# The code products of a one-hot placement, moved from VectorE to GpSimd, in a routed two-expert feed-forward kernel

## The chip, the cores and the metric

The kernel runs on 1 core of one Trainium2 chip. The metric is the device time of one execution in microseconds. Before the change it is 546.73 us, the median of 3 runs (546.14 to 547.59). The profile shown is of one execution.

## The reference, cut to what matters

A block of a state-space mixer with a layer norm, then a feed-forward of 8 experts of which each token takes the best two, then another layer norm. There are 8 x 512 = 4096 tokens of 256 numbers; the experts are 256 -> 1024 -> 256.

```python
x = _layernorm(x + attn(x))                       # scan over time, then a 256 x 256 projection
probs = softmax(einsum('nc,ec->ne', xf, router_w))
top_w, top_i = top_k(probs, 2)
top_w = top_w / sum(top_w)
comb = einsum('nk,nke->ne', top_w, one_hot(top_i, 8))
h = gelu(einsum('nc,ech->enh', xf, w1), approximate=False)
y = einsum('enh,ehc->enc', h, w2)
x = _layernorm(x + einsum('ne,enc->nc', comb, y))
```

## The kernel before, in words

The kernel has four stages. **First**, for each of 8 chunks of 512 tokens, it transposes, scans, projects, adds and normalises, and keeps the router's 8 logits of each token; GpSimd (`halves`, L437 to L451) splits the normalised rows into two f16 halves, two casts (L444) and two two-input subtractions (L449) a chunk. VectorE's `choose` (L805 to L825) finds each token's two experts for two chunks at a time.

**Second** comes routing. Only the two chosen experts are computed, so each of the 8192 (token, choice) pairs gets a slot in tiles of 256 slots that belong to one expert each. There are NJ = 39 tiles, that is NQ = 78 columns of P = 128 slots. VectorE works out each pair's slot and splits it into a row (slot & 127, `slr`) and a column (slot >> 7, `slj`), L878 to L894. The inverse map, from slot to token, is made with TensorE: for each group of 128 pairs, a 128 x 128 one-hot of the rows is multiplied with a 128 x 78 one-hot of the columns whose ones carry the token's code (`code`, f16, made by GpSimd at L426 to L432), and all 64 products are summed in `bank[0]`. The pairs go in NPART = 4 parts of NH = 16 groups. For each part VectorE makes `col1h[h]`, a comparison of `iota_r` with `slj` (L905), multiplies it in place with `code` (L907), and makes `row1h[h]`, a comparison with `slr` (L908). TensorE waits for the part (L577) and makes its 16 matmuls (L579).

Then VectorE, in this order and in order of its queue: the table of each tile's expert (L911 to L916), the first low half of a weight (`split_low(0, 0)`, L920), and, after a wait for `place_done` (L925), ten short operations that decode the sum into index columns (L927 to L940). The seventh of these, L935, releases `route_ready`, on which GpSimd (L496), SyncE (L385) and ScalarE (L735) wait.

**Third**, for each tile in use GpSimd gathers token rows by indirect DMA (L467), SyncE transposes them by DMA (L382), TensorE makes three f16 matmuls for each product of the first and of the second weight (L596 to L598, L615 to L617), ScalarE applies gelu (L719) and the pair's weight (L728), VectorE splits the result (L958, L960), and GpSimd scatters it with an addition (L490). Within the first tiles ScalarE and VectorE also split the experts' weights (L698, L920). **Fourth**, the last norm goes chunk by chunk.

GpSimd's queue around the change, in order: `halves` of the first seven chunks, the iota of `iota_r` (L456), `halves(B - 1)`, the wait for the stores of the halves (L495), the wait for `route_ready` (L496), the gathers. The order of each engine's work is written out by hand, and engines meet by semaphores alone. `link` (L766) makes VectorE wait for its own last instruction. `arena` holds the one-hots; the name `arena` in a row can be any of its buffers.

Of the kernel before, what the change touches and what calls it, by code (L numbers as in the profile page):

```python
# [26 lines left out]
ALU = mybir.AluOpType  # L27
# [3 lines left out]
P = 128  # L31
# [44 lines left out]
def build(nc, x, a, b, w_out, b_out, router_w, w1, w2, out, xh_rows, xs_rows, w_rows):  # L76
    B, S, D = x.shape
    E, _, H = w1.shape
    N = B * S
    NT = N // P  # L80
# [7 lines left out]
    NQ = NJ * SUB  # L88
    LAST = 5
    NPART = 4  # L90
    NH = NT * K // NPART
# [15 lines left out]
    with ExitStack() as ctx:  # L107
        def sb(name, shape, dt):
            return ctx.enter_context(nc.sbuf_tensor(name, shape, dt))

        def sem(name):
            return ctx.enter_context(nc.semaphore(name))
# [4 lines left out]
        def carve(home, cursor, shape, dt=F32):  # L117
            words = 1
            for d in shape:
                words *= d  # L120
            words = words if dt in (F32, I32, U32) else words // 2
            v = home[:, cursor[0]:cursor[0] + words]
            cursor[0] += words
            assert cursor[0] <= home.shape[-1], (cursor, home.shape)
            v = v if dt == F32 else v.bitcast(dt)
            names = "abcd"[:len(shape)]
            return v.rearrange(f"p ({' '.join(names)}) -> p {' '.join(names)}", **dict(zip(names, shape)))
# [20 lines left out]
        code = sb("code", [P, NPART, NH], F16)  # L148
# [33 lines left out]
        iota_r = carve(arena, at, [P, NH], F16)  # L182
        row1h = [carve(arena, at, [P, NH], F16) for _ in range(NPART)]
        col1h = [carve(arena, at, [NQ, NH], F16) for _ in range(NPART)]
# [37 lines left out]
        def rt(name, shape=(P, NT), dt=F32):  # L222
            return sb(name, list(shape), dt)
# [6 lines left out]
        slr, slj = rt("slr", (P, NT * K), F16), rt("slj", (P, NT * K), F16)  # L230
# [50 lines left out]
        exp_done = sem("exp_done")  # L281
        both_ready = sem("both_ready")
        rank_done = sem("rank_done")
        onehot_ready = sem("onehot_ready")
        place_done = sem("place_done")
        route_ready = sem("route_ready")
        tables_ready = sem("tables_ready")
# [107 lines left out]
        def _(pool):  # L395
# [41 lines left out]
            def halves(c):  # L437

                pool.wait_ge(norm_done, FT * (c + 1))
                if c >= HR:  # L440
                    pool.wait_ge(xh_stored[c % HR], 16 * (c // HR))
                for h in range(2):
                    t = slice(2 * h, 2 * h + 2)
                    last = nc.gpsimd.tensor_copy(xhl[c % HR][:, t, 0:D], xs[c % SR][:, t, :])  # L444
                last.then_inc(hi_done, 1)
                pool.wait_ge(hi_done, c + 1)
                for h in range(2):
                    t = slice(2 * h, 2 * h + 2)
                    last = nc.gpsimd.tensor_tensor(xhl[c % HR][:, t, D:2 * D], xs[c % SR][:, t, :],  # L449
                                                   xhl[c % HR][:, t, 0:D], ALU.subtract)  # L450
                last.then_inc(lo_done, 1)  # L451
# [5 lines left out]
                           ).then_inc(consts_made, 1)  # L457
            halves(B - 1)

            def column(kind, j, q):  # L460
                return bass.IndirectOffsetOnAxis(ap=idx[:, kind, j * SUB + q:j * SUB + q + 1], axis=0)

            def gather(j, u, half):
                if j >= 2:
                    pool.wait_ge(xgT_ready[u], 32 * half)
                for q in range(SUB):
                    nc.gpsimd.indirect_dma_start(  # L467
                        out=xg[u][:, q, :], out_offset=None, in_=xh_rows, in_offset=column(0, j, q)
                        ).then_inc(xg_loaded[u], 16)

            def gather_w(j, u, half):
                if j == 0:
                    pool.wait_ge(w_stored, 16 * K)
                if j >= 2:
                    pool.wait_ge(ys_ready, SUB * (j - 1))
                for q in range(SUB):
                    nc.gpsimd.indirect_dma_start(  # L477
                        out=wsl[u][:, q:q + 1], out_offset=None, in_=w_rows, in_offset=column(1, j, q)
                        ).then_inc(wsl_loaded[u], 16)

            def scatter(j, u, half):
                if j == 0:
                    for r in range(SR):
                        pool.wait_ge(xs_stored[r], 16 * (B // SR))
                    pool.wait_ge(dump_ready, 16)
                if j >= 1:
                    pool.wait_ge(y_added, 32 * j)
                pool.wait_ge(ys_ready, SUB * (j + 1))
                for q in range(SUB):
                    nc.gpsimd.indirect_dma_start(  # L490
                        out=xs_rows, out_offset=column(2, j, q),
                        in_=ys[u][:, q, :], in_offset=None, compute_op=ALU.add).then_inc(y_added, 16)
# [17 lines left out]
        def _(pe):  # L510
# [63 lines left out]
            pe.matmul(ranks, ones16[:, :], flat(incl), start=False, stop=True).then_inc(rank_done, 1)  # L574

            for h in range(NPART):
                pe.wait_ge(onehot_ready, h + 1)  # L577
                for n in range(NH):
                    last = pe.matmul(bank[0][:, 0:NQ], row1h[h][:, :, n], col1h[h][:, :, n],  # L579
                                     start=(h == 0 and n == 0), stop=(h == NPART - 1 and n == NH - 1))  # L580
# [182 lines left out]
        def _(dve):  # L763
            step = [0]

            def link(ins):  # L766
                step[0] += 1
                ins.then_inc(dve_step, 1)
                dve.wait_ge(dve_step, step[0])
# [131 lines left out]
            def over(v, n):  # L901
                return v.unsqueeze(1).to_broadcast([P, n, NH])

            for h in range(NPART):
                link(dve.tensor_tensor(col1h[h], iota_r[:, 0:NQ, :], over(slj[:, h * NH:(h + 1) * NH], NQ),  # L905
                                       ALU.is_equal))
                dve.tensor_tensor(col1h[h], col1h[h], over(code[:, h, :], NQ), ALU.mult)  # L907
                dve.tensor_tensor(row1h[h], iota_r, over(slr[:, h * NH:(h + 1) * NH], P), ALU.is_equal  # L908
                                  ).then_inc(onehot_ready, 1)

            link(dve.tensor_tensor(endt[:, :], base[:, :], nt[:, :], ALU.add))  # L911
            dve.tensor_scalar(used[:, :], endt[0:1, E - 1:E], float(NJ - LAST), None, ALU.max)
# [113 lines left out]
```

## Time and profile before

| what | value |
|---|---|
| median of 3 runs | 546.73 us |
| profiled execution | 546.1 us |
| its span, first to last instruction | 544.0 us |
| mean granted clock of TensorE | 0.924 of full speed |
| PE busy | 457.2 us (84%) |
| DVE busy | 308.7 us (57%) |
| POOL busy | 324.0 us (60%) |
| ACT busy | 242.1 us (45%) |

PE is TensorE's matmuls and PEld its weight loads, DVE is VectorE, ACT ScalarE, POOL GpSimd, SPq and POOLq the queues of SyncE and GpSimd. Start times count from the start of the span. The time of the profiled execution is 2.1 us longer than its span; that part lies around the span. An instruction's recorded time begins when the engine takes it up and can hold time in which it is kept waiting inside the engine; on DVE one instruction can start some 0.08 us before the last one's record ends.

### The profile page before, as it was taken

The numbers are of one execution on the slowest core, as the hardware profiler recorded it, in microseconds if no ns is written. First come the engines' busy times: TensorE is split into PE (matmuls) and PEld (weight loads), VectorE is DVE, ScalarE is ACT, GpSimd is POOL, SyncE is SP. The second block draws the span as 40 slices with busy tenths as digits, with TensorE's granted clock in tenths as the row PEclk, the third lists the DMA queues.
The fourth block names the chain that finished last, engine by engine and source line by source line (L and its number), as shares of the span: only waits on it lengthen the run. The fifth ranks groups of instructions, "written<-read, shape, count | busy, mean of one in ns | idle before, by whom it ended". The sixth has DMA issues, their size and how long they took to land.

```text
span 544.0 us, 12366 instructions
## 1 busy us (share of the span) xinstructions
PE 457.2 (84%) x3861; PEld 409.5 (75%) x3862; DVE 308.7 (57%) x650; ACT 242.1 (45%) x376; POOL 324.0 (60%) x285
## 2 busy tenths in 40 slices
PE   4998943529998998999999999999999999999100
PEld 4997942418887877888888888888888888888100
DVE  2589879918998863553454355355345435533083
ACT  3565778618665732332432333333233233332064
POOL 4045460162688887677667677667767767755333
PEclk9998985559999999999999999999999999999755
DMA  8989975063234444454354445346345444531494
GB/s 299 334 289 404 405 280 193 9 91 59 31 51 77 78 74 80 69 86 64 72 81 74 77 75 80 69 73 88 61 75 87 67 77 71 85 62 22 77 384 198
DMA packets 75033, 67.01 MB, mean 123 GB/s; under 512 B 47608, under 2 KB 65536, under 8 KB 75008
## 3 DMA queue, kind: packets, MB, share of 16 engines
q1 hardware_dynamic: 56352, 43.04, 26.0%
q0 software_dynamic: 16128, 18.93, 23.1%
q10 hardware_dynamic: 2528, 4.73, 2.4%
q8 instruction: 14, 0.23, 0.2%
q14 instruction: 11, 0.09, 0.1%
HBM read 34.91 MB, written 22.32 MB: 105 GB/s over the span
## 4 chain that ended last, share of the span: by engine, by line
PE 68%; DVE 8%; DMA 7%; ACT 5%; issue 4%; POOL 4%; SPq 1%; ACTq 1%; POOLq 0%; DVEq 0%
PE pool L617 10%; PE pool L615 10%; PE pool L616 10%; PE bank L596 5%; PE bank L597 5%; PE bank L598 5%; PE pool L596 5%; PE pool L597 5%; PE pool L598 5%; DMA arena<-xh_rows,idx 2%; PE pool L536 2%; ACT wbuf L752 2%; DMA arena<-arena 2%; PE pool L531 2%; POOL xs_rows L490 2%
## 5 line engine op out<-in xcount | busy, mean ns | idle before, releaser
L490 POOL DMA_INDIRECT xs_rows<-arena,idx x72 | 120.4, 1673 | 79.8 <-ACT arena L728 61.0
L958 DVE TENSOR_SCALAR arena<-arena,hs 128x512 f16<-128x512 f32 x144 | 70.4, 489 | 169.1 <-ACT arena L719 166.0
L615 PE MATMUL pool<-wbuf,arena 128*128 x576 | 157.0, 273 | 1.1 <-issue 1.1
L616 PE MATMUL pool<-wbuf,arena 128*128 x576 | 157.0, 273 | 0.0
L617 PE MATMUL pool<-wbuf,arena 128*128 x576 | 157.0, 273 | 0.0
L960 DVE SCALAR_TENSOR_TENSOR arena<-arena,hs 128x512 f16<-128x512 f32 x144 | 108.2, 752 | 5.1
L467 POOL DMA_INDIRECT arena<-xh_rows,idx x72 | 73.9, 1027 | 47.8 <-issue 44.7
L596 PE MATMUL bank<-arena,wbuf 128*128 128x256 f16 x288 | 79.6, 276 | 21.6 <-DMA arena<-arena 20.6
L477 POOL DMA_INDIRECT wsl<-w_rows,idx x72 | 84.0, 1167 | 22.8 <-issue 21.0
L728 ACT ACTIVATE arena<-pool,wsl 128x256 f32<-128x256 f32 x72 | 30.3, 471 | 145.6 <-PE pool L617 145.6
L597 PE MATMUL bank<-arena,wbuf 128*128 128x256 f16 x288 | 79.5, 276 | 0.0
L598 PE MATMUL bank<-arena,wbuf 128*128 128x256 f16 x288 | 79.5, 276 | 0.0
L598 PE MATMUL pool<-arena,wbuf 128*128 128x256 f16 x288 | 78.5, 273 | 0.0
L596 PE MATMUL pool<-arena,wbuf 128*128 128x256 f16 x288 | 78.5, 273 | 0.0
L597 PE MATMUL pool<-arena,wbuf 128*128 128x256 f16 x288 | 78.5, 273 | 0.0
L719 ACT ACTIVATE arena<-bank,unz 128x512 f32<-128x512 f32 x72 | 49.4, 687 | 52.4 <-PE bank L598 52.4
L719 ACT ACTIVATE arena<-pool,unz 128x512 f32<-128x512 f32 x72 | 49.5, 687 | 43.7 <-PE pool L598 43.0
L615 PEld LDWEIGHTS pool<-wbuf,arena 128*128 128x128 f16 x576 | 56.4, 98 | 7.9 <-issue 1.4
L616 PEld LDWEIGHTS pool<-wbuf,arena 128*128 128x128 f16 x576 | 56.4, 98 | 6.6
L617 PEld LDWEIGHTS pool<-wbuf,arena 128*128 128x128 f16 x576 | 56.4, 98 | 6.5
L596 PEld LDWEIGHTS bank<-arena,wbuf 128*128 x288 | 28.5, 99 | 26.6 <-issue 22.9
L920 DVE SCALAR_TENSOR_TENSOR wbuf<-wbuf,ws 128x2048 f16<-128x2048 f32 x16 | 37.0, 2345 | 2.7 <-ACT wbuf L698 2.5
(155 smaller groups left out, 591.7 us busy)
## 6 DMA issues: line engine op xcount, KB each, us to landing
wbuf<-L_ffn_w SPq DMA_DIRECT2D x16, 1024.0 KB, 8.4
arena<-L_attn_x SPq DMA_DIRECT2D x8, 512.0 KB, 4.9
xh_rows<-wbuf SPq DMA_DIRECT2D x8, 512.0 KB, 5.1
wbuf<-xs_rows ACTq DMA_DIRECT2D x8, 512.0 KB, 6.8
out<-wbuf SPq DMA_DIRECT2D x8, 512.0 KB, 2.7
xs_rows<-arena SPq DMA_DIRECT2D x4, 512.0 KB, 7.5
xs_rows<-wbuf SPq DMA_DIRECT2D x4, 512.0 KB, 7.9
arena<-xh_rows,idx POOLq DMA_INDIRECT x72, 2.8
```

The costliest lines, as they stand in the source:

```text
L467: nc.gpsimd.indirect_dma_start(out=xg[u][:, q, :], out_offset=None, in_=xh_rows, in_offset=column(0, j, q)).then_inc(xg_loaded[u], 16)
L477: nc.gpsimd.indirect_dma_start(out=wsl[u][:, q:q + 1], out_offset=None, in_=w_rows, in_offset=column(1, j, q)).then_inc(wsl_loaded[u], 16)
L490: nc.gpsimd.indirect_dma_start(out=xs_rows, out_offset=column(2, j, q), in_=ys[u][:, q, :], in_offset=None, compute_op=ALU.add).then_inc(y ...
L596: pe.matmul(o, w_hi, x_hi, start=(dc == 0), stop=False)
L597: pe.matmul(o, w_hi, x_lo, start=False, stop=False)
L598: last = pe.matmul(o, w_lo, x_hi, start=False, stop=(dc == DC - 1))
L615: pe.matmul(o, hh[u][:, hc, c], w_hi, start=(hc == 0), stop=False)
L616: pe.matmul(o, hh[u][:, hc, c], w_lo, start=False, stop=False)
L617: last = pe.matmul(o, hl[u][:, hc, c], w_hi, start=False, stop=(hc == HC - 1))
L719: act.activation(g[:, q, :], bank[q][:, :], ACT.Gelu, scale=unz[:, 0:1]).then_inc(gelu_done, 1)
L958: dve.tensor_scalar(hi, g[:, q, :], hs[:, 0:1], None, ALU.mult).then_inc(hh_done, 1)
L960: dve.scalar_tensor_tensor(out=lo, in0=g[:, q, :], scalar=hs[:, 0:1], in1=hi, op0=ALU.mult, op1=ALU.subtract).then_inc(h_ready, 1)
```

## The change

GpSimd multiplies `col1h[h]` with the codes, part by part, behind `halves(B - 1)` and ahead of its waits for the gathers. VectorE makes the two comparisons of each part, without the wait for its own first one. A column part is handed from VectorE to GpSimd by `col_found` and from GpSimd to TensorE by `col_ready`; TensorE waits for `row_ready` and `col_ready`.

```diff
-        onehot_ready = sem("onehot_ready")
+        col_found = sem("col_found")
+        col_ready = sem("col_ready")
+        row_ready = sem("row_ready")
...
             halves(B - 1)
 
+            for h in range(NPART):
+                pool.wait_ge(col_found, h + 1)
+                nc.gpsimd.tensor_tensor(col1h[h], col1h[h], code[:, h, :].unsqueeze(1).to_broadcast([P, NQ, NH]),
+                                        ALU.mult).then_inc(col_ready, 1)
...
             for h in range(NPART):
-                pe.wait_ge(onehot_ready, h + 1)
+                pe.wait_ge(row_ready, h + 1)
+                pe.wait_ge(col_ready, h + 1)
...
             for h in range(NPART):
-                link(dve.tensor_tensor(col1h[h], iota_r[:, 0:NQ, :], over(slj[:, h * NH:(h + 1) * NH], NQ),
-                                       ALU.is_equal))
-                dve.tensor_tensor(col1h[h], col1h[h], over(code[:, h, :], NQ), ALU.mult)
+                dve.tensor_tensor(col1h[h], iota_r[:, 0:NQ, :], over(slj[:, h * NH:(h + 1) * NH], NQ),
+                                  ALU.is_equal).then_inc(col_found, 1)
                 dve.tensor_tensor(row1h[h], iota_r, over(slr[:, h * NH:(h + 1) * NH], P), ALU.is_equal
-                                  ).then_inc(onehot_ready, 1)
+                                  ).then_inc(row_ready, 1)
```

## Rows read from the trace of the kernel before

**Rows 1.** The chain of waits, 88 to 119 us: start us, us, what.
```profile
89.60 0.81 DVE arena L907
90.41 1.14 DVE arena L908
91.55 0.73 DVE arena L905
...
100.98 2.26 DVE wbuf L920
103.24 0.16 DVE va L927
...
104.34 0.25 DVE idx L935
...
118.65 0.39 PE bank L596
```

**Rows 2.** Timelines of DVE, PE (its last part alone in the second row) and POOL.
```profile
88.76 0.81 DVE L905 TENSOR_TENSOR arena<-arena,slj 128x1248 f16<-128x1248 f16 x1
...
91.46 0.80 DVE L905 TENSOR_TENSOR arena<-arena,slj 128x1248 f16<-128x1248 f16 x1
...
99.55 0.16 DVE L911 TENSOR_TENSOR endt<-base,nt 128x8 f32<-128x8 f32 x1
...
91.61 10.70 PE L579 MATMUL bank<-arena 128*128 128x78 f16 x64 [7.56 <-DVE arena L908]
99.69 2.61 PE L579 MATMUL bank<-arena 128*128 128x78 f16 x16
...
106.34 1.20 POOL L467 DMA_INDIRECT arena<-xh_rows,idx  x1 [24.00 <-issue]
```

**Rows 3.** Windows: us, busy time by engine, PEclk, DMA share, GB/s.
```profile
88.80:99.60 10.80, 7.75 (x48) 6.72 (x48) 10.66 (x13) 10.35 (x11) 0.00 (x0) 0.50 0.37 126
103.00:118.60 15.60, 0.00 (x0) 0.00 (x0) 6.64 (x24) 3.29 (x2) 7.50 (x6) 0.50 0.46 62
```

**Rows 4.** Groups by shape: two of the DVE steps of a part, then operations of POOL.
```profile
L908 DVE TENSOR_TENSOR arena<-arena,slr 128x2048 f16<-128x2048 f16 x4 | 4.9, 1217 | 0.0
L907 DVE TENSOR_TENSOR arena<-arena,code 128x1248 f16<-128x1248 f16 x4 | 3.2, 808 | 0.1
...
L505 POOL TENSOR_SCALAR wbuf<-wbuf,mv,rstd 128x256 f32<-128x256 f32 x8 | 9.8, 1225 | 16.0 <-DVE shift L991 16.0
L449 POOL TENSOR_TENSOR wbuf<-wbuf 128x512 f16<-128x512 f32 x8 | 9.1, 1156 | 0.3
L444 POOL CAST wbuf<-wbuf 128x512 f16<-128x512 f32 x8 | 4.7, 614 | 11.6 <-ACT wbuf L654 11.6
```

**Rows 5.** Timeline of DVE, `choose` at 64 us, before POOL starts its casts.
```profile
64.15 0.23 DVE L817 TENSOR_TENSOR desk<-rev,k 128x64 f16<-128x64 f32 x1
```

**Rows 6.** Timeline of DVE and of POOL, the same steps at 79 us.
```profile
78.97 0.53 DVE L817 TENSOR_TENSOR desk<-rev,k 128x64 f16<-128x64 f32 x1
...
80.09 0.22 DVE L821 TENSOR_REDUCE k<-desk 128x8 f32<-128x64 f32 x1
80.35 0.96 DVE L822 TENSOR_TENSOR desk<-rev,k 128x64 f16<-128x64 f32 x1
...
80.07 2.27 POOL L449 TENSOR_TENSOR wbuf<-wbuf 128x512 f16<-128x512 f32 x2
```

**Rows 7.** Timeline of DVE and of POOL where POOL starts during a two-input DVE step.
```profile
157.19 2.34 DVE L920 SCALAR_TENSOR_TENSOR wbuf<-wbuf,ws 128x2048 f16<-128x2048 f32 x1
...
159.45 2.34 DVE L920 SCALAR_TENSOR_TENSOR wbuf<-wbuf,ws 128x2048 f16<-128x2048 f32 x1
...
156.54 1.02 POOL L477 DMA_INDIRECT wsl<-w_rows,idx  x1 [0.30 <-issue]
157.87 2.51 POOL L477 DMA_INDIRECT wsl<-w_rows,idx  x1 [0.30 <-issue]
```

## The prediction

> **What bounds the kernel now.** I read the chain of waits first, cut to the time of the routing. From 88.76 us to the first index column that is done, 104.59, the chain is VectorE without a gap: four times L905, L907, L908, then the expert table, a weight's low half (L920), and the decoding [rows 1]. After that come a gather, a transpose by DMA, and the first expert matmul at 118.65. Everything behind it hangs on that first matmul, so a microsecond on this chain is a microsecond of the time.
>
> The timeline shows who else is near. TensorE's 64 matmuls run from 91.61 to 102.31, and the last 16 take 2.61 us after the last one-hots [rows 2]. They end 0.9 us before L927 at 103.2: L920 covers them [rows 1]. The granted clock is 0.50 throughout this time, the 1.2 GHz level [rows 3]; TensorE stood idle before it, and it stands idle again from 103 to 118.6. GpSimd is idle for 24.0 us up to its first gather [rows 2], so the product lands on an engine with nothing else to do. The question is whether that engine can work while VectorE does.
>
> **VectorE's side.** L907 leaves, and so does the wait on L905. A part now starts every 2.70 us (L905 starts at 88.76 and at 91.46 [rows 2]). Without L907, L905 costs 0.73 (its piece of the chain where nothing waits on it, 91.55) and L908 1.13 to 1.14 [rows 1]: 1.86 us a part, with both long steps queued back to back. Saved: 4 x 0.84 = 3.4 us of VectorE.
>
> **GpSimd's side.** No row has its product on 128x1248 f16. The nearest is its two-input subtraction on 128x512, f32 in and f16 out, 1.156 us [rows 4], 2.26 ns an element. For 1248 elements that is **2.82 us**; four make 11.3 us against the 3.2 us that L907 took. From below, its one-input cast, 0.614 us for 512 [rows 4], gives 1.50 us. From above, the dearest elementwise row, L505, 1.225 us for 256 [rows 4], gives 5.97 us. I take 2.82: same operation class, same number of inputs.
>
> The Trainium skill, GPSIMD Engine Reference, section 4.1 Engine selection, calls a two-input elementwise step about twice slower on GpSimd than on VectorE. Taken on L907's 0.81 us that is an estimate of 1.62 us, and the sum below would be +3.5 instead of +8.3. The trace disagrees for f16: 2.26 ns an element against VectorE's 0.65 is 3.5 times [rows 4].
>
> **Do the two overlap?** Alone, VectorE's L817 takes 0.23 us on 64 elements [rows 5]. Under GpSimd's casts it takes 0.53, and L822, a like step, takes 0.96 and ends at 81.31, which is 0.08 after the first of GpSimd's two subtractions ends (80.07 + 1.16 = 81.23) [rows 4, 6]. L821, with one input, is not touched: 0.22. So a VectorE step with two SBUF inputs waits until GpSimd's current step is over, not in proportion. The reverse stands at 157.87: an indirect DMA that GpSimd generates takes 2.51 us instead of 1.02 and ends at 160.38, that is 0.85 after L920 (157.19 to 159.53) [rows 7]. It was let in although the next L920 was already queued, from 159.45. So they exclude each other in both directions, and the one that waits gets the next turn.
>
> The Trainium skill, SBUF — State Buffer, section Who interferes with whom, has the same as a rule: a VectorE instruction with two SBUF inputs and a GpSimd instruction that reads SBUF take an exclusive lock for the whole instruction. By it the two streams add up, as in the sum; without it the sum would be +0.5 (below). The page does not say who is next when both wait.
>
> All eight comparisons of the new loop have two inputs in SBUF (`iota_r` and `slj` or `slr`), as has L911 behind them.
>
> **The sum, in turns.** L905 of part 0 runs 88.76 to 89.57, L908 is queued at once and holds to 90.7. GpSimd, woken at about 89.65, has waited longer than the next L905 (queued at 90.6), so its product goes from 90.7 to 93.6, then L905 and L908 of part 1, then the next product, and so on. Four rounds of 1.86 + 2.82 = 18.7 us, and about 0.1 for each of four returns (the 0.08 above): 19.1 against 10.8 before (4 x 2.70, 88.76 to 99.55 where L911 is taken up [rows 2]). That is **+8.3 us**. The last product ends at 107.9. L911 waits for it, and the old tail of 3.6 us (99.6 to 103.2, L911 to L920) puts L927 at 111.5 instead of 103.2. TensorE's last 16 matmuls, 107.9 + 0.14 + 2.61 = 110.6, are still covered.
>
> **What costs nothing, and why.** The new waits on TensorE hold back only the matmuls and, behind them, the second weight's sum, which VectorE reads after decoding. GpSimd's waits stand in front of the gathers, which wait for L935 anyway, now near 112.8; its queue is free at 107.9, a cover of nearly 5 us. The three semaphores cost a hand-over each, some 0.1 us, behind the turns. No DMA is moved. The clock stays at its lower level either way.
>
> 546.1 (profiled execution; span 544.0) + 8.3 = 554.4. The median of the runs shown stands 0.6 above the profiled one, so for a median **555.0 us**. A measurement of this kernel tells about 0.3% (1.6 us) from no change.
>
> **Rivals.**
>
> *VectorE keeps its turn* (0.17). If back-to-back VectorE steps pass the port on among themselves, the eight comparisons end at 96.2, and the four products follow, 11.3 us, with one L920 (2.3) let in between: 109.8, then 0.14 + 2.61 of TensorE's last part, L927 at 112.6. +9.4, **556.1**. Against it: GpSimd was let in between two queued L920 [rows 7].
>
> *Only VectorE is held* (0.07). GpSimd's product runs during L908, only L905 waits. A part then takes 0.8 + 0.1 + 2.8 = 3.7; L911 at 103.6; +4.0, **550.7**. For it: no row has an elementwise step of GpSimd waiting; rows 7 are of descriptor generation.
>
> *No exclusion at f16* (0.08), the rival on the other side: same time or a little less. The long f16 steps read at half the bytes, and perhaps the port suffices. Then the products chain from 89.65 at 2.82 each, the last ends at 100.9, TensorE at 103.7; VectorE is free at 99.8. L927 moves by +0.5: **547.2**. It decides if L905 and L908 keep their 0.80 and 1.22 us while GpSimd works. Should the product be cheap as well (1.50), TensorE becomes the bound: it starts 0.84 earlier and needs its 10.70 us, ends at 101.5, and L927 gains at most 1.6 us, 0.29%. This is the best that the change can do, and why I leave nearly nothing for faster. Against it: rows 6, where L822's 64 elements are held for a whole step of GpSimd.
>
> *The product is cheap, in turns* (0.06): 1.50 us, 4 x (1.86 + 1.50) + 0.4 = 13.8; +3.0, **549.7**. *It is dear* (0.09): above 3.7 us, up to 5.97, where it is 4 x 3.15 = 12.6 more: over 558.5, up to 567.6. For either: this shape, with a broadcast input of 16-element runs, is not in the trace. The skill's factor of two, named above, lies near the cheap end: 550.2 by the estimate of 1.62 us.
>
> **How the numbers follow.** Turns with 2.82 us: 0.53, 555.0; its own range, 553.5 to 556.5, is for the returns (0 to 0.2 each) and the product's 2.6 to 3.0. The range 550.4 to 558.5 takes in turns, VectorE first and one side held (0.77), and a little of the cheap and dear products (0.03). Left out: no exclusion (0.08) and the rest (0.12). Slower by over 0.3%: 0.53 + 0.17 + 0.07 + 0.06 + 0.09 = 0.92, less 0.01 for a mixture that hides more: 0.91. Within 0.3%: 0.08. Faster: 0.01.
>
> **What would show it.** In the changed kernel: four products on GpSimd of 2.8 us (longer in their records if they wait there); L905 or L908 of parts 1 to 3 recorded at 3 us and more instead of 0.80 or 1.22, ended 0.1 to 1 us behind a product; the stretch from the first L905 to L911 19 us instead of 10.8; L927's counterpart at about 111.5; the first expert matmul at 127 instead of 118.65, and nothing changed after it. I am wrong if the comparisons keep their durations beside a product, if the products take clearly more or less than 2.8 us of GpSimd, if L927 is released by TensorE and not by VectorE's own order, or if the delay at L927 and that of the end differ by over 1 us.

## The result and the profile after

| | before | changed |
|---|---|---|
| median | 547.13 us (7 runs, 546.14 to 549.22) | 553.17 us (7 runs, 549.86 to 555.32) |
| span of the profiled execution | 544.0 us | 551.0 us |
| granted clock, mean | 0.924 | 0.913 |

The medians are 6.0 us apart. The ratio is taken from all runs and is 1.0103, that is +5.6 us, with a 95% interval of 1.007 to 1.0136 (+3.8 to +7.4). The forecast was +8.3 us, 555.0, range 550.4 to 558.5.

The timeline of VectorE of the changed kernel, with the one of GpSimd behind it (L913 is the column comparison, L915 the row comparison, L918 the first step of the expert table, L934 the first of the decoding, L464 the moved product):

```profile
88.63 0.81 DVE L913 TENSOR_TENSOR arena<-arena,slj 128x1248 f16<-128x1248 f16 x1
89.36 1.22 DVE L915 TENSOR_TENSOR arena<-arena,slr 128x2048 f16<-128x2048 f16 x1
90.49 3.16 DVE L913 TENSOR_TENSOR arena<-arena,slj 128x1248 f16<-128x1248 f16 x1
93.57 1.21 DVE L915 TENSOR_TENSOR arena<-arena,slr 128x2048 f16<-128x2048 f16 x1
94.70 3.16 DVE L913 TENSOR_TENSOR arena<-arena,slj 128x1248 f16<-128x1248 f16 x1
...
103.13 2.50 DVE L918 TENSOR_TENSOR endt<-base,nt 128x8 f32<-128x8 f32 x1
...
109.10 0.22 DVE L934 TENSOR_SCALAR va<-bank 128x78 int32<-128x78 int32 x1
```

```profile
89.52 3.46 POOL L464 TENSOR_TENSOR arena<-arena,code 128x1248 f16<-128x1248 f16 x1 [7.32 <-DVE arena L913]
93.73 3.47 POOL L464 TENSOR_TENSOR arena<-arena,code 128x1248 f16<-128x1248 f16 x1 [0.74 <-DVE arena L913]
...
102.16 3.46 POOL L464 TENSOR_TENSOR arena<-arena,code 128x1248 f16<-128x1248 f16 x1 [0.74 <-DVE arena L913]
```

The same step, 128x1248, is recorded at 0.81 us once and at 3.15 to 3.16 three times. Each of the long ones ends 0.67 us behind the end of a product: the first product ends at 92.98, the first long L913 at 93.65, and between them lies most of its own 0.80. The product is recorded at 3.46, but it began at 89.52, while L915 held until 90.58: 1.06 us of it is waiting, 2.40 is the step. That is the turn-taking that the forecast assumed, in the order that it assumed: comparison, comparison, product. A part starts every 4.21 us (94.70 after 90.49), where it was 2.70 [rows 2]. L918 on 8 columns, recorded at 0.16 before [rows 2], takes 2.50 and ends with the last product (105.63 and 105.62).

Chain of waits and TensorE's timeline of the changed kernel:

```profile
90.58 3.07 DVE arena L913
93.65 1.14 DVE arena L915
94.78 3.08 DVE arena L913
...
103.21 2.44 DVE endt L918
...
106.91 2.26 DVE wbuf L927
109.17 0.16 DVE va L934
...
124.75 0.39 PE bank L604
```

```profile
93.13 2.54 PE L587 MATMUL bank<-arena 128*128 128x78 f16 x16 [9.22 <-POOL arena L464]
...
105.76 2.58 PE L587 MATMUL bank<-arena 128*128 128x78 f16 x16 [1.65 <-POOL arena L464]
```

The chain is VectorE's still, and the time sits in the pieces of 3.07 us and 2.44 us, all charged to VectorE although what holds them is GpSimd. TensorE's last part ends at 108.34, 0.8 before the decoding, covered by the low half L927 as before. From the first comparison to the decoding it is 20.47 us against 14.41 (+6.06); to the first expert matmul 36.12 against 29.89 (+6.2; 124.75 - 88.63 and 118.65 - 88.76). The span grew by 7.0 us, and 0.9 of it lies behind the first expert matmul (426.25 against 425.35 us). In the thirteen profiles of this study that stretch took between 424.3 and 427.4 us, in no order that the edits explain. A single span therefore tells nothing of 1 or 2 us; below, positions are read in the traces, and times from many runs.

### The profile page after: what moved, and what is told of

Same layout as the page of the kernel before. It is cut to its first block, busy times and chain, and to the rows that moved or that the text cites. A ratio compares the mean times of both kernels' runs of the same rounds, so it can differ in the third digit from the quotient of the medians.

```text
span 551.0 us, 12370 instructions
## 1 busy us (share of the span) xinstructions
PE 456.6 (83%) x3861; PEld 407.8 (74%) x3862; DVE 316.8 (58%) x646; ACT 241.7 (44%) x376; POOL 335.9 (61%) x289
## 4 chain that ended last, share of the span: by engine, by line
PE 69%; DVE 9%; DMA 7%; POOL 5%; issue 4%; ACT 4%; SPq 1%; ACTq 0%; POOLq 0%; DVEq 0%
PE pool L623 10%; PE pool L625 10%; PE pool L624 10%; PE bank L604 5%; PE bank L606 5%; PE bank L605 5%; PE pool L606 5%; PE pool L604 5%; PE pool L605 5%; PE pool L543 3%; PE pool L538 2%; DMA arena<-xh_rows,idx 2%; POOL xs_rows L497 2%; ACT wbuf L760 2%; DMA arena<-arena 2%
## 5 line engine op out<-in xcount | busy, mean ns | idle before, releaser
L604 PE MATMUL bank<-arena,wbuf 128*128 128x256 f16 x288 | 80.5, 280 | 19.7 <-DMA arena<-arena 18.8
L474 POOL DMA_INDIRECT arena<-xh_rows,idx x72 | 76.2, 1059 | 30.3 <-issue 28.0
L484 POOL DMA_INDIRECT wsl<-w_rows,idx x72 | 80.4, 1116 | 23.1 <-issue 21.3
L605 PE MATMUL bank<-arena,wbuf 128*128 128x256 f16 x288 | 80.5, 279 | 0.0
L606 PE MATMUL bank<-arena,wbuf 128*128 128x256 f16 x288 | 80.5, 279 | 0.0
L927 DVE SCALAR_TENSOR_TENSOR wbuf<-wbuf,ws 128x2048 f16<-128x2048 f32 x16 | 37.0, 2345 | 2.6 <-ACT wbuf L706 2.5
```

The lines of the kernel that those rows point to most:

```text
L474: nc.gpsimd.indirect_dma_start(out=xg[u][:, q, :], out_offset=None, in_=xh_rows, in_offset=column(0, j, q)).then_inc(xg_loaded[u], 16)
L484: nc.gpsimd.indirect_dma_start(out=wsl[u][:, q:q + 1], out_offset=None, in_=w_rows, in_offset=column(1, j, q)).then_inc(wsl_loaded[u], 16)
L604: pe.matmul(o, w_hi, x_hi, start=(dc == 0), stop=False)
L605: pe.matmul(o, w_hi, x_lo, start=False, stop=False)
L606: last = pe.matmul(o, w_lo, x_hi, start=False, stop=(dc == DC - 1))
```

## The experiments

Times are medians beside runs of the kernel before on the same chip. The ratios with their intervals are taken from all runs and differ from those of the medians by up to 0.8 us. "Decoding" is the start of the first decoding step, "first matmul" that of the first expert matmul, both counted from the first comparison; before: 14.41 and 29.89 us.

**1. All products behind all comparisons.**

```diff
             for h in range(NPART):
+                pool.wait_ge(row_ready, NPART)
                 pool.wait_ge(col_found, h + 1)
```

> The changed kernel, but GpSimd starts its four products only when all eight comparisons are done. Theory (exclusive turns; a product needs 2.35 to 2.40 us and the other 1.06 us of its 3.46 us record is waiting for L915): the comparisons are 0.80 and 1.22 us, all eight end at about 96.1 us, a product that nobody holds up is recorded at 2.4 us; with one low half of a weight (2.33 us) let in between, the first decoding step comes at about 110.6 us, some 554.5 us in all. Rival one (both engines slow each other in proportion, the product really costs 3.46 us): products stay near 3.46 us alone, and the decoding comes at about 114. Rival two (hand-overs by semaphore are the cost): with one hand-over in place of four the time falls by 3 us or more against the changed kernel, to about 550.

Measured: 555.32 against 547.02, ratio 1.0152 (1.0117 to 1.0187); decoding at 22.89. GpSimd's timeline for the first and the third product, then VectorE's:

```profile
97.36 2.55 POOL L465 TENSOR_TENSOR arena<-arena,code 128x1248 f16<-128x1248 f16 x1 [14.02 <-DVE arena L916]
102.64 4.74 POOL L465 TENSOR_TENSOR arena<-arena,code 128x1248 f16<-128x1248 f16 x1
```

```profile
91.63 0.80 DVE L914 TENSOR_TENSOR arena<-arena,slj 128x1248 f16<-128x1248 f16 x1
92.35 1.22 DVE L916 TENSOR_TENSOR arena<-arena,slr 128x2048 f16<-128x2048 f16 x1
...
97.46 2.78 DVE L921 TENSOR_TENSOR past<-iota_j,endt 1x312 f32<-1x312 f32 x1
...
100.77 1.95 DVE L924 TENSOR_SCALAR expert<-expf 1x39 int32<-1x39 f32 x1
102.64 2.33 DVE L928 SCALAR_TENSOR_TENSOR wbuf<-wbuf,ws 128x2048 f16<-128x2048 f32 x1
```

The comparisons alone are 0.80 and 1.22 us; a product that nobody holds is 2.55, not 3.46: rival one (proportional slowing) falls. The third product meets the low half L928 (2.33) and is recorded at 4.74, its own 2.4 and the other's 2.33. With one hand-over in place of four the time does not fall, it rises by 2 us: rival two falls, and experiment 2, which keeps all four hand-overs and loses the 6 us, says the same. The order of experiment 1 is also what the forecast called "VectorE keeps its turn", +9.4 there, +8.3 here. The expected decoding of about 110.6 us came out at 112.66, since the first comparison began 1.1 us later in this run than in the changed kernel, and the products with the low half took 12.5 us (97.36 to 109.89), not 11.9.

**2. One input of each comparison in PSUM.** Rows and columns are packed as f16 pairs, copied once, and read from there. Nothing is computed otherwise.

```diff
...
+            link(dve.tensor_scalar(slrj_p.bitcast(I32), slrj[:, :].bitcast(I32), 0x7FFFFFFF, None, ALU.bitwise_and))
...
-                dve.tensor_tensor(col1h[h], iota_r[:, 0:NQ, :], over(slj[:, h * NH:(h + 1) * NH], NQ),
+                dve.tensor_tensor(col1h[h], iota_r[:, 0:NQ, :], over(slj_p[:, h * NH:(h + 1) * NH], NQ),
                                   ALU.is_equal).then_inc(col_found, 1)
-                dve.tensor_tensor(row1h[h], iota_r, over(slr[:, h * NH:(h + 1) * NH], P), ALU.is_equal
+                dve.tensor_tensor(row1h[h], iota_r, over(slr_p[:, h * NH:(h + 1) * NH], P), ALU.is_equal
```

> The changed kernel, but the tokens' rows and columns (the second input of the comparisons) are copied into PSUM first, packed as f16 pairs by one more step of about 0.2 us, and the comparisons read them there: each has one input in SBUF. Theory (a comparison is held only because both inputs are in SBUF): the comparisons keep about 0.8 and 1.2 us beside a product (up to 1.3 and 2.1 if an input in PSUM makes them slower), the products take 2.4 us each one behind the other, from 89.9 to 99.6 us, and TensorE ends near 102.3: between 1 us faster and 0.5 us slower than before, 546 to 547.6 us; up to 3 us slower if the comparisons are at half speed. Rival one (GpSimd and VectorE share SBUF's bandwidth): comparisons of 2 to 3 us again, 551 us or more. Rival two (hand-overs): as the changed kernel, 553.

Measured: 547.75 against 547.02, ratio 1.0009 (0.9991 to 1.0027): the 6 us are gone. Groups of the stretch 88 to 101 us, by shape:

```profile
L467 POOL TENSOR_TENSOR arena<-arena,code 128x1248 f16<-128x1248 f16 x4 | 10.2, 2578 | 7.6 <-DVE arena L917 7.6
...
L919 DVE TENSOR_TENSOR arena<-arena,bank 128x2048 f16<-128x2048 f16 x4 | 4.9, 1215 | 0.0
L917 DVE TENSOR_TENSOR arena<-arena,bank 128x1248 f16<-128x1248 f16 x4 | 3.2, 800 | 0.1
L924 DVE TENSOR_TENSOR past<-iota_j,endt 1x312 f32<-1x312 f32 x1 | 2.7, 2741 | 0.0
```

The same eight comparisons keep 0.80 and 1.22 us while GpSimd works through its four products without a gap, 89.72 to 99.89. L924 and L922 of the expert table still have both inputs in SBUF, and they are still held (2.74 and 1.15 us). So it is the second SBUF input, not the amount of work beside it: L922 reads 8 columns and is held, the comparisons read up to 2048 and are not. Decoding starts at 14.28, where 13.9 would do: VectorE gets to it late, through these two.

**3. Two of the four products on GpSimd** (ON_POOL is 2; VectorE makes the others as before).

```diff
-            for h in range(NPART):
+            for h in range(ON_POOL):
                 pool.wait_ge(col_found, h + 1)
...
```

> Only the products of parts 0 and 1 are made by GpSimd, those of parts 2 and 3 by VectorE as before. Theory (each moved product costs the time by which it holds VectorE, 2.35 us, less the 0.84 us of VectorE that it saves): parts 0 and 1 start 4.21 us apart, parts 2 and 3 2.70, so L911's counterpart comes 3.0 us later than before, at about 102.6, and the time is about 550.1 us. Rival (a loss that comes once, at the last product, where VectorE waits with the expert table): most of the 6 us is gone, 547 to 548 us, or all of it stays.

Measured: 549.18 against 547.02, +2.2 us of the medians; ratio 1.0054 (1.0032 to 1.0077), that is +3.0 us (1.8 to 4.2). The stretch to the expert table is 13.83 us in the trace, 10.79 before and 14.50 plus a hold of 2.34 in the changed kernel: +3.04, as expected. The loss comes with each product, about 1.5 us apiece.

**4. The wait that went, by itself.** The product stays on VectorE, behind the row comparison.

```diff
...
+                pe.wait_ge(row_found, h + 1)
                 pe.wait_ge(onehot_ready, h + 1)
...
-                link(dve.tensor_tensor(col1h[h], iota_r[:, 0:NQ, :], over(slj[:, h * NH:(h + 1) * NH], NQ),
-                                       ALU.is_equal))
-                dve.tensor_tensor(col1h[h], col1h[h], over(code[:, h, :], NQ), ALU.mult)
+                dve.tensor_tensor(col1h[h], iota_r[:, 0:NQ, :], over(slj[:, h * NH:(h + 1) * NH], NQ),
+                                  ALU.is_equal).then_inc(col_found, 1)
                 dve.tensor_tensor(row1h[h], iota_r, over(slr[:, h * NH:(h + 1) * NH], P), ALU.is_equal
+                                  ).then_inc(row_found, 1)
+                dve.wait_ge(col_found, h + 1)
+                dve.tensor_tensor(col1h[h], col1h[h], over(code[:, h, :], NQ), ALU.mult
                                   ).then_inc(onehot_ready, 1)
```

> The kernel before, with the product on VectorE behind the row comparison instead of between the two, so that VectorE's wait for its own column comparison is met when it comes. It measures the other part of the change, the wait that went. Theory: 0.11 us a part (0.84 against 0.73 us), 0.45 us in all: the first decoding step at 102.7 instead of 103.17, about 546.7 us against 547.1, not to be told from no change by the time alone. Rival: the wait costs nothing, and the step stays at 103.17.

Measured: 547.21 against 547.02, 1.001 (0.9986 to 1.0034). Decoding at 13.92, 0.49 earlier: the wait is worth what was expected there. The first matmul came at 30.02, so the gain did not arrive.

**5. The product in halves.** As experiment 2, each product cut in two.

```diff
+                for q in range(2):
+                    some = col1h[h][:, q * NJ:(q + 1) * NJ, :]
+                    last = nc.gpsimd.tensor_tensor(some, some, code[:, h, :].unsqueeze(1).to_broadcast([P, NJ, NH]),
+                                                   ALU.mult)
+                last.then_inc(col_ready, 1)
```

> As the kernel with the comparisons' second input in PSUM, but each product of GpSimd is cut into two of 128x624. It sizes the term that was priced too high: a product alone was recorded at 2.55 to 2.60 us, not 2.82. Theory (a fixed part per instruction: a line through 1.156 us for 512 elements and 2.55 for 1248 has 0.19 us fixed and 1.89 ns an element, so that a price in proportion to 512 elements overstates): the halves are recorded at 1.37 us, and eight take 10.6 to 11 us in place of 10.17. Rival (no fixed part, f16 inputs are cheaper than the f32 ones of the subtraction): the halves take 1.28 us and eight take 10.2.

Measured, groups of GpSimd up to 99 us (a single execution, 550.34, too few to judge the time):

```profile
L469 POOL TENSOR_TENSOR arena<-arena,code 128x624 f16<-128x624 f16 x6 | 8.1, 1379 | 7.6 <-DVE arena L920 7.6
```

1.38 us a half, against 1.37 from the line with a fixed part: 0.19 us and 1.89 ns an element, drawn through 512 f32 elements [rows 4] and 1248 f16 ones, meets the 624 between them. The f16 sizes alone, 624 and 1248, give nearly the same line (0.21 and 1.88). Pricing 1248 elements in proportion to 512 counted the fixed part 2.4 times. The last two halves met VectorE's steps and were recorded at 1.62 and 3.56 us, the latter held for the whole of the low half. Most of the late decoding, at 16.82, comes from that wait of 2.2 us. The cut has its part in it: the first six halves took 8.03 us, which makes 10.7 for eight against 10.17 for four products, and VectorE, held by shorter steps, comes to the low half sooner (10.49 us after the first comparison, 12.02 in experiment 2), ahead of the last half.

**6 to 8. The low half behind the decoding**, in the kernels of experiments 2, 4 and before.

```diff
-            split_low(0, 0)
             dve.wait_ge(place_done, 1)
...
+            split_low(0, 0)
             split_low(1, 0)
```

> The comparisons' second input in PSUM, products on GpSimd, and VectorE's first low half of a weight (2.33 us) moved behind the decoding, ahead of the second. Theory: decoding no longer waits for VectorE but for TensorE, whose last part starts when the last product ends: stage start + 11.2 + 2.6, that is 13.9 us after the first comparison instead of 14.4 in the kernel before, 0.3 to 0.5 us faster than before and not to be told by the time, 546.5. Rival: the low half was not on the chain there either, and moving it delays the first expert matmul; then the first expert matmul comes later by up to 2.3 us.

> The product stays on VectorE, behind the row comparison (no met wait of its own), and the first low half of a weight is moved behind the decoding. Theory: TensorE's 64 matmuls are then the bound, 10.2 us from 91.3: decoding starts 13.1 us after the first comparison instead of 14.4, a gain of 1.3 us, about 545.7 against 547.0, at the edge of what the time can tell; the best that the change could have given. Rival: the moved step comes into the way of the first expert tile, and the gain is not passed on.

> The kernel before with only the first low half of a weight moved behind the decoding. Theory: decoding starts when TensorE is done, 0.6 to 0.7 us earlier (13.7 us after the first comparison instead of 14.4): 546.4. Rival: no change of the first expert matmul, since the moved step is in the way later.

| kernel | decoding | second gather, us | first matmul | median (before 546.71) | ratio (95%) |
|---|---|---|---|---|---|
| 6: experiment 2 + low half | 13.83 | 3.03 | 29.85 | 547.97 | 1.0026 (1.0012 to 1.0041) |
| 7: experiment 4 + low half | 13.15 | 3.04 | 29.33 | 547.15 | 1.0000 (0.9979 to 1.0021) |
| 8: before + low half | 13.55 | 3.04 | 29.87 | 547.30 | 1.0006 (0.9986 to 1.0026) |

The decoding came as early as expected in all three, bound by TensorE. The expected gains in time did not come: 7 and 8 cannot be told from before, and 6, where 546.5 was expected, is slower by 1.3 us. Number 7, VectorE and GpSimd:

```profile
103.36 0.24 DVE L931 TENSOR_SCALAR va<-bank 128x78 int32<-128x78 int32 x1 [1.41 <-PE bank L582]
...
107.91 4.61 DVE L925 SCALAR_TENSOR_TENSOR wbuf<-wbuf,ws 128x2048 f16<-128x2048 f32 x2
```

```profile
106.56 1.20 POOL L469 DMA_INDIRECT arena<-xh_rows,idx  x1 [23.03 <-issue]
108.07 3.04 POOL L469 DMA_INDIRECT arena<-xh_rows,idx  x1 [0.31 <-issue]
```

The moved step starts at 107.91, the second gather of the first tile at 108.07, and the gather's generation is held to the end of it: 3.04 us instead of 0.98. The first matmul waits for that gather. The hold goes one way only, though. The first low half ends near 110.2, the gather at 111.11, in the middle of the second low half, and the two low halves together take 4.61 us, as much as when nothing runs beside them (2.33 each). VectorE is not held by the gather.

**9. Both low halves behind the first tile's gathers**, in the kernel of number 7.

```diff
+            dve.wait_ge(xg_loaded[0], 16 * SUB)
             split_low(0, 0)
             split_low(1, 0)
```

> As the kernel with the product behind the row comparison and the first low half moved behind the decoding, but both low halves also wait until the first tile's two gathers have landed. Where the low half came at once, it ran beside the second gather's generation, whose record was 3.04 us instead of 0.97, and the gain of 1.26 us at the decoding was gone at the first expert matmul. Theory (the same exclusion, VectorE's two-input step against GpSimd's gather): the second gather is 0.97 us again, the decoding stays at 13.15 us after the first comparison, the first expert matmul comes 28.7 to 29.0 us after it instead of 29.33 (29.89 in the kernel before), and the time is 0.5 to 1.2 us under that of before, about 546. Rival (the stretch from gather to matmul varies by itself or hangs on the store of the weights): the second gather is short again, but the first matmul stays near 29.5 to 30.

Measured: 544.45 against 546.48, ratio **0.9958 (0.9941 to 0.9975)**, 2.0 us faster. GpSimd's timeline:

```profile
106.06 1.20 POOL L469 DMA_INDIRECT arena<-xh_rows,idx  x1 [22.76 <-issue]
107.57 0.98 POOL L469 DMA_INDIRECT arena<-xh_rows,idx  x1 [0.30 <-issue]
108.85 0.95 POOL L469 DMA_INDIRECT arena<-xh_rows,idx  x1 [0.30 <-issue]
110.11 0.95 POOL L469 DMA_INDIRECT arena<-xh_rows,idx  x1 [0.30 <-issue]
```

All four gathers of token rows for the first two tiles are free; the third took 2.48 us in the kernel before. What the low halves hold now are the two gathers behind these, of the pairs' weights (L479, 2.72 and 1.96 us), and the first matmul does not wait for those: it starts at 118.40, the second of them ends at 119.12. Decoding at 13.14, first matmul at 28.67, 1.22 earlier than before. From the start of the second gather to the first matmul it is 10.83 us, in number 7 it was 11.47; 10 and 11 below show the same against 6 and 8 (10.51 against 11.31, 10.89 against 11.62). So the late low halves give back 0.6 to 0.8 us at the first matmul, less than the 2.06 us by which the gather was held. The place of the first matmul is the expected one. The time is not: 2.0 us by the medians and 2.3 by the ratio (1.4 to 3.2), where 0.5 to 1.2 was expected. Where the rest comes from, behind the first matmul, was not traced.

**10 and 11. The same with GpSimd's product and PSUM, and on the kernel before alone.**

```diff
-            split_low(0, 0)
             dve.wait_ge(place_done, 1)
...
+            dve.wait_ge(xg_loaded[0], 16 * SUB)
+            split_low(0, 0)
             split_low(1, 0)
```

> The change's own product on GpSimd, with everything that stood in its way taken away: comparisons with their second input in PSUM, both low halves behind the first tile's gathers. It asks whether moving the product can pay at all here. Theory: decoding starts when TensorE is done, 13.8 us after the first comparison, because GpSimd's four products take 10.2 us in a row; that is 0.7 us later than in the kernel where the product stayed behind the row comparison (13.14), so the time is about 545.2, between that kernel (544.45) and before (546.5). Rival: the gain of that kernel came from the late low halves alone, and where the product is made does not matter: the same time as there.

> The kernel before, with only the two low halves put behind the first tile's gathers. Theory: the decoding starts 13.5 us after the first comparison (14.41 before), no gather of the first two tiles is held up (0.95 to 0.98 us each; before, the third took 2.48), and the first expert matmul comes 28.9 to 29.2 us after the first comparison instead of 29.89: 0.7 to 1.5 us faster than before, about 545.3, some 0.5 us slower than with the product behind the row comparison. Rival: the whole gain of 2 us needs both.

With GpSimd's product: 546.41 against 547.07, 0.9988 (0.9968 to 1.0009), decoding 13.83, first matmul 29.04. On the kernel before: 545.91 against 547.07, 0.9974 (0.9955 to 0.9993), decoding 13.58, first matmul 29.16. The positions in the trace are the expected ones to 0.1 us. The times are not: about 545.2 and 545.3 were expected, number 10 cannot be told from before, and number 11 gains 1.2 us by the medians (1.4 by the ratio). The intervals of 9, 10 and 11 overlap, so that the product behind the row comparison adds anything in time to the late low halves is likely, not shown. With everything out of its way, the moved product still leaves the decoding 0.7 us later than the product that stayed: 13.83 against 13.14.

## Why the prediction was right, and where it was off

- **What bounds**: right. A delay of 6.06 us at the decoding came out as 6.2 at the first expert matmul and 6.0 between the medians.
- **VectorE's side**: right. 1.86 us a part once nothing waits; the wait that went was 0.12 of each 0.84 saved (experiment 4).
- **Exclusion, both ways, in turns**: right for the elementwise steps, including who is next. It held for f16 steps of 1248 and 2048 elements: the products waited for L915, and L913 for the products. Experiment 2 shows its cause, experiment 1 excludes proportional sharing, and experiments 1 and 5 show it again at other steps.
- **What the gather was taken to show**: misread, with luck. The gather of [rows 7] was held by an L920 and then ran 0.85 us into the next one, but that next L920 is recorded at 2.34 us, its usual duration: nothing held it, as nothing held any of the sixteen L920 of that profile (2.33 to 2.35 us). The row shows that VectorE holds a gather, not a turn that GpSimd takes from VectorE, and number 7 shows the same (4.61 us for two low halves). That a waiting elementwise step of GpSimd does get such a turn was a guess from this row, and only the changed kernel shows it.
- **The rivals of exclusion**: "only VectorE is held" and "no exclusion at f16" fall on the products' 1.06 us of waiting and L913's 3.16.
- **The price of the product**: the mis-sized term. Taken as 2.82 us in proportion to 512 elements and with 0.1 for each return; measured 2.55 alone, and 4.21 - 1.86 = 2.35 us of VectorE's time when in turns, probably because GpSimd starts up while it waits. 4 x (2.92 - 2.35) = 2.3 us of the 8.3: +6.0, as measured. A line through two sizes would have given it, but the trace of before had the subtraction in one size only, and the forecast set the fixed part to nothing without a reason. By its own sign, products that take clearly less than 2.8 us, this term was wrong.
- **The range**: the measured 553.17 us lies 0.3 below the forecast's own range for turns, 553.5 to 556.5, since that range began at a product of 2.6 us. It lies inside 550.4 to 558.5 because the range was widened downwards for a rival, only VectorE held, that is not what happened.
- **What costs nothing**: right. TensorE's last part stayed covered, and the gathers found GpSimd idle for 6.66 us.
- **The change can gain at most 1.6 us**: nothing contradicts it. The limit of TensorE's 64 matmuls was met in number 7 (decoding 1.26 us earlier) without the change.

The Trainium skill's factor of two for such a step on GpSimd (GPSIMD Engine Reference, section 4.1 Engine selection) is not borne out here: 2.55 against 0.81 us is 3.1 times. Its rule of the exclusive lock (SBUF — State Buffer, section Who interferes with whom) is, for the elementwise steps: 3.16 against 0.81 us. The same section infers of `tensor_tensor` that it leaves the generation of descriptors alone. The step beside the gather of number 7 is a `scalar_tensor_tensor`, also with two SBUF inputs, and there the generation took 3.04 us against 0.98; no row shown here has a `tensor_tensor` beside a gather.

## What to carry to other kernels

An idle GpSimd is no help for a two-input elementwise step if VectorE is working on two SBUF inputs at the same time: the two add up, and the slower engine does the step at 3 times the price. Before moving such a step, look for short VectorE records that grow beside GpSimd's, price the step with a fixed part and a slope, and see whether the other side can read one input from PSUM. A long two-input VectorE step with slack should stand where GpSimd generates no gather that someone waits for: here that alone gave 1.2 us (number 11), while the product's better place on VectorE gave nothing by itself (experiment 4).

## What the runs showed of the hardware that was not expected

- A VectorE step with one SBUF input was held too: L924 of experiment 1, `tensor_scalar` on 1x39, took 1.95 us beside a product instead of 0.17, and ended 0.03 us behind that product (102.72 and 102.69). The same step was held in experiment 5, 0.75 us. Its neighbour L923, a reduction, was not held (0.47, under the same product). Why the one is and the other is not stays open.
- A comparison that reads one f16 input from PSUM costs the same as with both in SBUF, 0.80 and 1.22 us.
- The first tile's second gather lands 5.67 us after its start in the kernel before, 6.64 in experiment 4 and 6.96 in experiment 2, though its generation is held in none of them. What makes this spread stays open; it is where the 0.49 us that experiment 4 gained at the decoding went before the first matmul.
